# Expert weights laid out in SBUF as consecutive rows per partition

## The diff under test

W1's 256 rows lie as rows 2p and 2p+1 on partition p instead of p and 128+p, and W2's 512 rows as 4p to 4p+3 instead of p, 128+p, 256+p, 384+p. One partition's share of either is then 4 KB in a row in DRAM (before: two pieces of 2 KB, and four of 1 KB). For the contraction to match, the transposes of the job's rows take every second column, the products with W1 take every fourth column of it as the stationary operand, and b1 is staged as four consecutive values per partition. The products with W2 are written as before.

```diff
@@ constants (SyncE)
             for e in range(NE):
-                cload(bias_stage[:, e, 0:NF], b1[e].rearrange("(f p) -> p f", p=P))
+                cload(bias_stage[:, e, 0:NF], b1[e].rearrange("(p f) -> p f", p=P))
@@ load_up (SyncE)
-                sp.dma_start(w1s[k], W1[bass.ds(e, 1), :, :].rearrange("e (k p) f -> p (e k) f", p=P)).then_inc(w1_in[k], 16)
+                sp.dma_start(w1s[k], W1[bass.ds(e, 1), :, :].rearrange("e (p k) f -> p (e k) f", p=P)).then_inc(w1_in[k], 16)
@@ load_down (SyncE)
-                sp.dma_start(w2s[k], W2[bass.ds(expert_reg[j], 1), :, :].rearrange("e (f p) n -> p (e f) n", p=P)).then_inc(w2_in[k], 16)
+                sp.dma_start(w2s[k], W2[bass.ds(expert_reg[j], 1), :, :].rearrange("e (p f) n -> p (e f) n", p=P)).then_inc(w2_in[k], 16)
@@ turn (TensorE), kind "xT"
                     for k in range(2):
-                        last = pe.transpose(bank(kind, n)[:, 0, k * P:(k + 1) * P], xs[at][:, k * P:(k + 1) * P], ident[:, :])
+                        last = pe.transpose(bank(kind, n)[:, 0, k * P:(k + 1) * P], xs[at].rearrange("r (p k) -> r k p", k=2)[:, k, :], ident[:, :])
@@ job_up (TensorE)
                 for f in (2 * part, 2 * part + 1):
                     for k in range(2):
-                        last = pe.matmul(wide("U", n)[:, f * P:(f + 1) * P], w1s[at][:, k, f * P:(f + 1) * P], xT[at][:, k, :], start=(k == 0), stop=(k == 1))
+                        last = pe.matmul(wide("U", n)[:, f * P:(f + 1) * P], w1s[at][:, k, :].rearrange("q (p f) -> q f p", f=NF)[:, f, :], xT[at][:, k, :], start=(k == 0), stop=(k == 1))
```

## What the kernel has to compute

```python
# x (2, 4096, 256) fp32
h = layernorm(x) * (1 + ca) + sa
x = x + ga * attention(h)           # 16 heads of width 16, softmax over the query axis
h = layernorm(x) * (1 + cb) + sb
# the part the change touches: 8 experts, top 2 of them per row
topk_vals, topk_idx = top_k(h @ Wg + bg, 2)
a  = relu(einsum('bsd,edf->bsef', h, W1) + b1)   # d = 256, f = 512
eo = einsum('bsef,efd->bsed', a, W2) + b2
mixed = sum(take_along_axis(eo, topk_idx) * softmax(topk_vals))
x = x + gb * (gamma * layernorm(mixed + h) + beta)
```

## Baseline

| What | Value |
|---|---|
| median time of 3 runs | 5563.71 us |
| time of the profiled execution | 5562.25 us |
| its span | 5560.5 us |
| PE busy | 4935.8 us (89%) |
| PE weight load busy | 1922.9 us (35%) |
| DVE busy | 5076.3 us (91%) |
| ACT busy | 4292.5 us (77%) |
| POOL busy | 3558.0 us (64%) |
| DMA moved | 495.98 MB in 500531 packets, mean 89 GB/s |
| packets under 2 KB | 411232 |
| `w1s` load, SyncE queue, x161 | 512.0 KB, 3.9 us to landing |
| `w2s` load, SyncE queue, x161 | 512.0 KB, 4.3 us to landing |
| `xs` load, SyncE queue, x161 | 128.0 KB, 2.9 us to landing |
| loads into `E` from the expert weights, x46 | 512.0 KB, 4.5 us to landing |

### Its profile

How to read it: one execution, slowest core, us unless ns; L and a number is a source line. 1 busy time by engine, 2 the same in 40 slices (tenths; PEclk the granted TensorE clock), 3 DMA queues, 4 the chain that set the end, 5 groups by cost and what they waited for, 6 DMA issues and landing times. The chain is left out here.

```text
span 5560.5 us, 91238 instructions
## 1 busy us (share of the span) xinstructions
PE 4935.8 (89%) x30925; PEld 1922.9 (35%) x31496; DVE 5076.3 (91%) x10206; ACT 4292.5 (77%) x3386; POOL 3558.0 (64%) x4831
## 2 busy tenths in 40 slices
PE   3888889999999999899989999989999999999954
PEld 1222223333333333333333333333333333344334
DVE  3999999999999999999999999999999999999921
ACT  1888888888878887788877888788887888878831
POOL 1566656665777666766577666776577766676543
PEclk7999999999999999999999999999999999999988
DMA  5442222344343334444324443333434433454235
GB/s 147 107 116 33 33 27 65 76 86 94 80 98 85 77 76 95 99 92 85 76 76 100 94 81 79 86 93 79 92 85 97 90 74 78 95 127 99 75 132 191
DMA packets 500531, 495.98 MB, mean 89 GB/s; under 512 B 38112, under 2 KB 411232, under 8 KB 500064
## 3 DMA queue, kind: packets, MB, share of 16 engines
q1 hardware_dynamic: 462784, 424.55, 34.5%
q0 software_dynamic: 12288, 33.57, 2.0%
q10 hardware_dynamic: 24992, 31.99, 1.7%
HBM read 363.09 MB, written 126.89 MB: 88 GB/s over the span
## 5 line engine op out<-in xcount | busy, mean ns | idle before, releaser
L866 DVE TENSOR_SCALAR_CACHE_REDUCE E<-S 128x1024 f32<-128x1024 f32 x4096 | 4804.3, 1216 | 229.3 <-PE S L714 216.1
L773 ACT ACTIVATE E<-E,row_min 128x4096 f32<-128x4096 f32 x1024 | 3799.7, 3711 | 958.5 <-DVE row_min L873 954.7
L714 PE MATMUL S<-qT,kT 128*128 128x512 bf16 x7621 | 2278.2, 385 | 285.4 <-DVE E L866 178.8
L725 PE MATMUL R<-E,wsum 128*32 128x512 f32 (+1 forms) x16384 | 1991.8, 558 | 148.2 <-POOL wsum L1090 147.6
L1086 POOL TENSOR_TENSOR rz<-zsum,minus_one 128x1 f32<-128x1 f32 x1024 | 565.6, 552 | 1426.2 <-ACT E L773 1413.6
L714 PEld LDWEIGHTS S<-qT,kT 128*128 128x128 bf16 x8192 | 598.4, 98 | 2113.0 <-DVE E L866 1494.2
L1106 POOL TENSOR_TENSOR pool_sum<-pool_sum,E 128x1024 f32<-128x1024 f32 x448 | 1071.4, 2391 | 37.3
L725 PEld LDWEIGHTS R<-E,wsum 128*32 128x32 f32 x16384 | 323.0, 108 | 1026.3 <-issue 818.1
L1104 POOL TENSOR_SCALAR E<-E,rz 128x1024 f32<-128x1024 f32 x448 | 502.4, 1122 | 0.4
L677 PEld LDWEIGHTS M<-xT,w1s 128*128 128x128 f32 x2576 | 339.0, 193 | 56.6 <-issue 11.7
L688 PE MATMUL M<-w2s,hid 128*128 128x256 f32 x1288 | 348.7, 395 | 6.3 <-ACT hT L779 6.3
(11 more groups left out here) (205 smaller groups left out, 2651.8 us busy)
## 6 DMA issues: line engine op xcount, KB each, us to landing
w1s<-in_L_ffn_W SPq DMA_DIRECT2D x161, 512.0 KB, 3.9
w2s<-in_L_ffn_W SPq DMA_DIRECT2D x161, 512.0 KB, 4.3
sorted_dram<-hid SPq DMA_DIRECT2D x12, 2816.0 KB, 24.3
qT<-q_dram SPq DMA_DIRECT2D x256, 128.0 KB
kT<-k_dram SPq DMA_DIRECT2D x256, 128.0 KB
E<-in_L_ffn_W SPq DMA_DIRECT2D x46, 512.0 KB, 4.5
bias_s<-bias_dram SPq DMA_DIRECT2D x161, 130.0 KB
xs<-sorted_dram SPq DMA_DIRECT2D x161, 128.0 KB, 2.9
```

Source lines behind the costliest of these rows:

```text
L714: last = pe.matmul(S[n % 3][:, h, :], kT[b % 2][:, tile_cols(tile)], qT[b % 2][:, q0:q0 + 512], start=True, stop=True)
L725: last = pe.matmul(R[32 * q:32 * q + 32, h, :], wsum[T % 3][:, DH * (1 - e):DH * (3 - e)], heads[:, q, e, h, :], start=(tile == 0 and e == ...
L773: nc.scalar.activation(E[T % RING][:, :], E[T % RING][:, :], ACT.Exp, bias=row_min[T % 3][:, :], scale=-1.0, accum_out=zsum[T % 3][:, :]). ...
L866: dve.tensor_scalar(E[T % RING][:, ch * CHUNK:(ch + 1) * CHUNK].rearrange("p (h n) -> p h n", h=2), S[n % 3][:, :, :], -1.0, None, ALU.mul ...
```

## A guess before measuring

VectorE was taken to set the pace for most of the span, TensorE close behind. A gain of 1 to 4 us from shorter weight transfers, with no price reaching the end, gave 5560 us, range 5550 to 5605.

## Measured

Run time went up by 2.9%.

The change made the kernel slower: 5723.04 us (median of 4 runs) against 5563.91 us, a ratio of 1.0286, 95% interval 1.0268 to 1.0304. The profiled execution took 5723.32 us, with a span of 5721.6 us: 161 us more than the span before. TensorE's mean granted clock was 0.976 of full speed in the profile before and 0.982 after, so a lower clock is not the cause.

What follows compares the result with a forecast made beforehand.

Steps and rivals of the forecast that it cites:

- VectorE's pass over the scores paces the attention: Most of the span: 4096 passes of 1216 ns; VectorE busy 194.32 of 200 us, TensorE 189.89; weight loads hidden there.
- an fp32 weight load, already at half rate (0.89 ns a column), would hide a slower read: TensorE's strided weight loads: 0.89 ns per fp32 column, twice what full clock needs, leaves room; no price reaching the end.
- The price, if there was one: TensorE's strided W1 load: another 0.89 x 128 = 114 ns, 16 times a job, 1.8 us a job.
- How much of it comes through: Main part, 161 jobs: 290 us added TensorE work against about 220 us idle; some 70 us come through as late chunks.
- The prediction's slower case: Strided load costs 290 us of TensorE work, some 70 come through: 5635 us; slower by over 0.2% given 0.30.
- the last 200 us hide most of it: At the end, in the slower case, 1.2 us of slack hides most of the strided load's 1.8 us a job.
- shorter weight transfers are worth 1 to 4 us: Fewer, longer descriptors help only in the last 200 us, where DMA is about three quarters busy: 1 to 4 us in all.

## Afterwards

### Why the prediction was wrong

The forecast was 5560 us (5550 to 5605), no change; measured was 5723.04 us, 2.86% slower. **The main cause is the fp32 weight load of TensorE for the product with W1, which takes every fourth column, 16 bytes apart: it went from 192 to 329 ns, 16 times a job. With this read alone put into the kernel before, it took 5723.88 us.**

- **That VectorE's pass over the scores paces the attention, with TensorE close behind: right**, and it is how the loss was passed on. VectorE's idle time in front of that pass rose from 229.3 to 366.0 us and its busy time by 19 us, together 156 of the 158 us by which the attention grew. (The passes themselves hardly got longer: for the most part the 19 us are records that overlapped before and do not now.)
- **That an fp32 weight load, already at half rate (0.89 ns a column), would hide a slower read: this is the step that failed.** It held at a step of 8 bytes (196 ns, and the kernel took 5562.3 us with the product so read) and failed at 16, where the load took 329 ns, and half of a job's product, eight loads and matmuls, 1.93 us instead of 1.05. The trouble was to judge both steps by one argument. The Trainium skill, Advanced Engine Details and Errata, section SBUF Cachelines, says that lines in SBUF are 16 bytes and that it takes at least two accesses on a line to hide its latency. By that rule 8-byte steps of fp32, two to a line, would be free, and 16-byte steps, one to a line, would not. The load of this product agrees, 4 ns against 137. The load of the transposes does not quite: it went from 141 ns contiguous to 196 ns at 8-byte steps. Both loads take 196 ns at 8 bytes, so the product's may have been held at 192 ns by something else than the read; no run shows it.
- **The price, if there was one: nearly right.** It was put at 114 ns a load and 1.8 us a job; a job's product grew from 2 x 1.05 to 2 x 1.93 us, 1.76 us a job and 110 ns a load. The estimate doubled the time of a column; why the load slows by this much no run shows.
- **How much of it comes through: mis-sized.** The prediction's slower case took TensorE's mean idle time, some 220 us while jobs run among the scores, off the added 290 us and kept 70, which made 5635 us; its range ended below that, at 5605. About 160 came through. The 220 us were near the truth, which is 229 us in a run with the same reads, but in part by luck: they were scaled up from 200 us of a trace that lacks some matmuls. What failed is that all of it would be used up: with the strided read alone 145 us of idle time were left. Idle time in the mean is not slack that late work can use. There are only three score buffers, and in the 7 us behind the start of each product with W1 VectorE's passes lost 196 us more than before, of which some 42 us were gained back elsewhere. About the same amount of work in pieces of 0.22 us, made by repeating score products, still cost 84 us; in bursts of 0.88 us it cost 161; with half of the products strided, 126 us in bursts of 0.39 us, it cost 43. The repeats are score products and not weight loads, so the comparison holds the amount of work about equal, not its kind.
- **That the last 200 us hide most of it: right.** There the product went from 2.02 to 3.97 us a job, 45 us over 23 jobs, but all that follows the last pass over the scores took 252.2 us. That is within the 248.2 to 253.0 us of the profiles without the 16-byte read.
- **That shorter weight transfers are worth 1 to 4 us: not seen.** With the long pieces and contiguous reads the kernel took 5564.26 us beside 5563.02 before (ratio 1.0002, 0.9993 to 1.0012). The packets fell by 19% and the loads landed 0.1 to 0.2 us sooner, where no one waits for them. The interval reaches from 3.9 us faster to 6.7 us slower, so a gain of 1 to 4 us is neither shown nor excluded.

Half of the products strided gives the same story from the other side: 126 us of added work, 43 us lost. What is left open is how much the order of the pieces on TensorE matters; the pieces were not moved to other chunks.

### What to carry to other kernels

A layout that makes DMA's pieces longer moves a stride into the reads of the engines: price that read, for each engine and each step in bytes, before the DMA side, and look first whether anyone waits for the DMA at all. For the fp32 stationary operand of this product a step of two elements cost 4 ns a load and nothing in the kernel's time, and one of four cost 137 ns and 161 us; so W2's layout, whose price in this kernel is the step of four in W1's columns, is the half to question first (the layout of W1 alone was not run). And where the pacing engine is fed through a few buffers, do not subtract the feeder's mean idle time from its added work: here 30% of the work came through when spread thin and 57% in bursts, where TensorE had been busy for about 4138 of the 4367 us from the first to the last job among the scores (read in the run with contiguous reads, whose trace lacks no matmuls there).

### What the runs showed of the hardware

- A 128x128 fp32 weight load of the product with W1: 192 ns contiguous, 196 at 8-byte steps, 329 at 16-byte steps (medians of its record). Eight of them with their matmuls took 1.05, 1.10 and 1.93 us.
- The weight load of the transposes behaved otherwise: 141 ns contiguous and 196 at 8-byte steps, the first row from the view of that line before, the second after. At 0.1 us a job this shows in no time.

```profile
L622 PEld LDWEIGHTS M<-ident,xs x322: 138/141/143, 871.4 to 5236.4; 128*128 128x128 f32 x161
```

```profile
L624 PEld LDWEIGHTS M<-ident,xs x322: 194/196/218, 871.9 to 5392.0; 128*128 128x128 f32 x161
```

- Before, weight loads of the product with W1 lay under its matmuls (193 and 276 ns mean; 8 loads took 1.08 us, so they were (1.08 - 0.19) / 7 = 0.127 us apart). With 16-byte steps they set the flow: 8 of them take 1.94 us, (1.94 - 0.33) / 7 = 0.230 us apart, and the matmul beside them reads 386 ns, though its own operand has not changed. The matmul's record then holds the wait for the load, so a slow operand is looked for in the load's record and not in the matmul's. The matmuls' rows of the two pages, before and after:

```profile
L677 PE MATMUL M<-xT,w1s 128*128 128x128 f32 x2576 | 342.8, 276 | 0.0
```

```profile
L679 PE MATMUL M<-xT,w1s 128*128 128x128 f32 x2576 | 623.5, 386 | 0.0
```
